# Eight-choice feed-forward: units masked through TensorE's sum ahead of the relu, logits three tiles ahead, loops written out

### What is the reference?

```python
def _L2_ffn_ref(x, m1, m2, mb, w1, w2, b2):
    ...
    lr = xf @ m1
    mask_logits = jnp.einsum('bl,lxy->bxy', lr, m2) + mb
    quant_mask = jnp.argmax(mask_logits, axis=-1)
    ...
    w = w1p[j, quant_mask]
    mid = jnp.einsum('ai,aji->aj', xf, w)
    relu = jax.nn.relu(mid)
    v = w2p[j, quant_mask]
    res = jnp.einsum('ai,aij->aj', relu, v) + b2
...
x = x + jnp.tanh(g_ffn[2]) * _L2_ffn_ref(_layernorm(x, axis=-1), ...)
```

### What does the change do?

The pick now writes a tile `miss` in the rounded type: 0 where a unit is picked, negative where not. TensorE multiplies it by the identity times 2^100 (`far`) and adds the units onto it in the same bank, so that the relu gives 0 for every unit that is not picked; keep is gone, and the relu writes `hidc` itself. The logits are issued three tiles ahead and apart from the units; `miss` has two buffers of its own. The residual sum is split into `result` and `add`, with two halves of `tmp`. Loops over tiles are written out, so that addresses are constants.

```diff
+        def units(t):
+            g, c = divmod(t, TPG)
             pe.wait_ge(s["lrT"], past["lrT"] + g + 1)
+            at_least(pe, s["eq"], t - 1, past["eq"])
+            pe.matmul(k.bank[2 + t % 2][:, :], k.lrT[g % 2][:, c * P:(c + 1) * P], k.m2, start=True, stop=True)\
+                .then_inc(s["logits"], 1)
+
+        def middle(t):
+
+            g, c = divmod(t, TPG)
+            pe.wait_ge(s["picked"], past["picked"] + t + 1)
             at_least(pe, s["hid"], t - 1, past["hid"])
-            pe.matmul(k.bank[2 + c % 2][:, :], k.lrT[gp][:, c * P:(c + 1) * P], k.m2, start=True, stop=True)\
-                .then_inc(s["logits"], 1)
-            pe.matmul(k.bank[4 + c % 2][:, :], k.hT[gp][:, c * P:(c + 1) * P], k.w1c, start=True, stop=True)\
+            pe.matmul(k.bank[4 + t % 2][:, :], k.far, k.miss[t % 2], start=True, stop=False)
+            pe.matmul(k.bank[4 + t % 2][:, :], k.hT[g % 2][:, c * P:(c + 1) * P], k.w1c, start=False, stop=True)\
                 .then_inc(s["mid"], 1)
...
+        front(0)
+        low_rank(0)
+        for t in range(3):
+            units(t)
+        middle(0)
+        for t in range(TILES):
+            g, c = divmod(t, TPG)
+            turn(t)
+            if c == 0 and g + 1 < GROUPS:
+                front(g + 1)
+            if t + 3 < TILES:
+                units(t + 3)
+            if t + 1 < TILES:
+                middle(t + 1)
+            if c == 0 and g + 1 < GROUPS:
+                low_rank(g + 1)
+            multiply(t)
...
+        def relu(t):
             act.wait_ge(s["mid"], past["mid"] + t + 1)
-            at_least(act, s["hid"], t - 1, past["hid"])
-            act.activation(k.relu[c % 2][:, :], k.bank[4 + c % 2][:, :], ACT.Relu).then_inc(s["relu"], 1)
...
+        turned(0)
+        low_rank(0)
+        relu(0)
+        for t in range(TILES):
+            g, c = divmod(t, TPG)
+            turned_hidden(t)
+            if c == 0 and g + 1 < GROUPS:
+                turned(g + 1)
+            if t + 1 < TILES:
+                relu(t + 1)
+            if c == 0 and g + 1 < GROUPS:
+                low_rank(g + 1)
...
-        def largest(t, c):
+        def largest(t):
 
             dve.wait_ge(s["logits"], past["logits"] + t + 1)
-            dve.tensor_reduce(k.top[:, 0:D1], blocks(k.bank[2 + c % 2][:, :]), AX_X, ALU.max)
-            dve.drain()
-            dve.tensor_tensor(blocks(k.eq[c % 2][:, :]), blocks(k.bank[2 + c % 2][:, :]),
-                              k.top[:, 0:D1].unsqueeze(2).broadcast_to([P, D1, D2]), ALU.is_equal)
-            dve.drain().then_inc(s["eq"], 1)
-
-        def peak(t, c):
+            at_least(dve, s["picked"], t - 1, past["picked"])
+            dve.tensor_reduce(k.top[:, 0:D1], blocks(k.bank[2 + t % 2][:, :]), AX_X, ALU.max)
+            dve.drain()
+            dve.tensor_tensor(blocks(k.eq[t % 2][:, :]), blocks(k.bank[2 + t % 2][:, :]),
+                              k.top[:, 0:D1].unsqueeze(2).broadcast_to([P, D1, D2]), ALU.is_equal).then_inc(s["eq"], 1)
+
+        def peak(t):
 
             dve.wait_ge(s["ranked"], past["ranked"] + t + 1)
-            dve.tensor_reduce(k.top[:, 16 + 8 * (c % 2):24 + 8 * (c % 2)], blocks(k.eq[c % 2][:, :]), AX_X, ALU.max)\
+            dve.tensor_reduce(k.top[:, 16 + 8 * (t % 2):24 + 8 * (t % 2)], blocks(k.eq[t % 2][:, :]), AX_X, ALU.max)\
                 .then_inc(s["peak"], 1)
 
-        def keep(t, c):
-
-            dve.wait_ge(s["picked"], past["picked"] + t + 1)
-            dve.wait_ge(s["relu"], past["relu"] + t + 1)
-            at_least(dve, s["pT"], t - 1, past["pT"])
-            dve.scalar_tensor_tensor(out=k.hidc[c % 2][:, :], in0=k.eq[c % 2][:, :], scalar=0.0,
-                                     in1=k.relu[c % 2][:, :], op0=ALU.is_equal, op1=ALU.mult).then_inc(s["hid"], 1)
-
-        def add(t, c):
-            dve.drain()
+        def result(t):
             dve.wait_ge(s["out"], past["out"] + t + 1)
-            x = k.X[:, bass.ds(t, 1), :]
-            dve.scalar_tensor_tensor(out=k.tmp[:, 0:P], in0=k.bank[7 - 6 * (c % 2)][:, 0:P], scalar=k.gates[:, 6:7], in1=k.b2c,
-                                     op0=ALU.mult, op1=ALU.add)
+            dve.scalar_tensor_tensor(out=k.tmp[:, t % 2 * P:(t % 2 + 1) * P], in0=k.bank[7 - 6 * (t % 2)][:, 0:P],
+                                     scalar=k.gates[:, 6:7], in1=k.b2c, op0=ALU.mult, op1=ALU.add)
             dve.drain().then_inc(s["X"], 1)
-            dve.tensor_tensor(x, x, k.tmp[:, 0:P].unsqueeze(1), ALU.add)
-
-        def prologue():
-            layer_stats(dve, k, 0, s["stats"])
-            normalise(0)
-            largest(0, 0)
-            layer_stats(dve, k, 1, s["stats"])
-            peak(0, 0)
-            largest(1, 1)
-            keep(0, 0)
-            normalise(1)
-            peak(1, 1)
-
-        def body(g, gp, first, last):
-            for c in range(TPG):
-                t = g * TPG + c
-                if c < 2 or not last:
-                    largest(t + 2, c % 2)
-                if c < 3 or not last:
-                    keep(t + 1, (c + 1) % 2)
-                if c > 0 or not first:
-                    add(t - 1, c + 1)
-                if c < 2 or not last:
-                    peak(t + 2, c % 2)
-                if c == 1 and not last:
-                    layer_stats(dve, k, g + 2, s["stats"])
-                elif c == 2 and not last:
-                    normalise(g + 2)
-
-        run_groups(dve, prologue, body, lambda: add(TILES - 1, 1))
+
+        def add(t):
+            x = k.X[:, t, :]
+            dve.tensor_tensor(x, x, k.tmp[:, t % 2 * P:(t % 2 + 1) * P], ALU.add)
...
+        dve.tensor_scalar(k.far, CONST(k.const, "ident"), 2.0 ** 100, None, ALU.mult).then_inc(s["f2_far"], 1)
+        layer_stats(dve, k, 0, s["stats"])
+        normalise(0)
+        largest(0)
+        layer_stats(dve, k, 1, s["stats"])
+        peak(0)
+        largest(1)
+        normalise(1)
+        peak(1)
+        largest(2)
+        peak(2)
+        for t in range(TILES):
+            g, c = divmod(t, TPG)
+            if t + 3 < TILES:
+                largest(t + 3)
+            if t >= 1:
+                result(t - 1)
+            if c == 1 and g + 2 <= GROUPS:
+                layer_stats(dve, k, g + 2, s["stats"])
+            elif c == 2 and g + 2 <= GROUPS:
+                normalise(g + 2)
+            if t + 3 < TILES:
+                dve.wait_ge(s["ranked"], past["ranked"] + t + 4)
+            if t >= 1:
+                add(t - 1)
+            if t + 3 < TILES:
+                peak(t + 3)
+        result(TILES - 1)
+        add(TILES - 1)
...
             pool.wait_ge(s["peak"], past["peak"] + t + 1)
...
-            pool.tensor_tensor(eq, eq, top, ALU.subtract).then_inc(s["picked"], 1)
...
+            at_least(pool, s["mid"], t - 1, past["mid"])
...
+            pool.tensor_tensor(k.miss[t % 2].rearrange("p (j y) -> p j y", j=D1), eq, top, ALU.subtract)\
+                .then_inc(s["picked"], 1)
...
-        self.relu = [ffn("relu0"), ffn("relu1")]
+        self.miss = [rounded(n, "work", F2_BUF.at[n][0], GT) for n in ("miss0", "miss1")]
+        self.far = rounded("far", "work", F2_BUF.at["far"][0], P)
```

More of the change, by code:

```diff
@@ L1536, in __init__ @@
             {n: GROUPS + 1 for n in ("stats", "rstd", "xn")} | {n: GROUPS for n in ("lnT", "hT", "lr", "lrT")}
-            | {n: TILES for n in ("logits", "mid", "eq", "ranked", "peak", "picked", "relu", "hid", "pT", "hidT", "out",
-                                  "X")})
+            | {n: TILES for n in ("logits", "mid", "eq", "ranked", "peak", "picked", "hid", "pT", "hidT", "out", "X")}
+            | {"f2_far": 1})
     def tensor(self, pe):
@@ L1542, in tensor, with front @@
         ident = CONST(k.const, "ident")
-        def front(n, np_):
+        def front(n):
             pe.wait_ge(s["xn"], past["xn"] + n + 1)
@@ L1549, in front, with low_rank, turn @@
             last.then_inc(s["lnT"], 1)
+        def low_rank(n):
             pe.wait_ge(s["hT"], past["hT"] + n + 1)
-            pe.matmul(k.bank[0][0:DL, :], k.m1, k.hT[np_][:, :], start=True, stop=True).then_inc(s["lr"], 1)
-        def units(t, c, gp, g):
+            pe.matmul(k.bank[0][0:DL, :], k.m1, k.hT[n % 2][:, :], start=True, stop=True).then_inc(s["lr"], 1)
+        def units(t):
+            g, c = divmod(t, TPG)
             pe.wait_ge(s["lrT"], past["lrT"] + g + 1)
+            at_least(pe, s["eq"], t - 1, past["eq"])
[4 more added lines that the diff above has]
+            pe.wait_ge(s["picked"], past["picked"] + t + 1)
             at_least(pe, s["hid"], t - 1, past["hid"])
-            pe.matmul(k.bank[2 + c % 2][:, :], k.lrT[gp][:, c * P:(c + 1) * P], k.m2, start=True, stop=True)\
-                .then_inc(s["logits"], 1)
-            pe.matmul(k.bank[4 + c % 2][:, :], k.hT[gp][:, c * P:(c + 1) * P], k.w1c, start=True, stop=True)\
+            pe.matmul(k.bank[4 + t % 2][:, :], k.far, k.miss[t % 2], start=True, stop=False)
```

(83 more changed lines are left out.)

### What does the profiler show before the change?

The page is one execution under the profiler, slowest core; times in us unless marked ns, Lnnn a source line. Parts: engine busy times, 40 slices in busy tenths (PEclk is TensorE's granted clock), DMA queues, the critical chain, the costliest instruction groups (busy, mean ns, idle before and its releaser), DMA issues.

```text
span 2077.2 us, 40097 instructions
## 1 busy us (share of the span) xinstructions
PE 1634.8 (79%) x13714; PEld 1204.5 (58%) x13714; DVE 1333.4 (64%) x3503; ACT 741.6 (36%) x1317; POOL 498.3 (24%) x609
## 2 busy tenths in 40 slices
PE   5998688979999997997189076777799710999998
PEld 3666255557888884666067043444466610888887
DVE  4776477767667766887133276777688784566564
ACT  2554144432333323663045041222366300444443
POOL 3231233310000002431500613434343206011111
PEclk9999699989999998997589597878899755999999
DMA  2041000000000000041021220000000002100000
GB/s 99 12 144 61 0 2 2 1 1 1 1 0 0 0 0 21 18 166 61 38 66 38 60 62 1 1 0 0 21 17 7 10 0 83 45 9 8 10 9 8
DMA packets 36963, 56.22 MB, mean 27 GB/s; under 512 B 3382, under 2 KB 28345, under 8 KB 35648
## 3 DMA queue, kind: packets, MB, share of 16 engines
q1 hardware_dynamic: 32032, 44.79, 6.6%
q0 software_dynamic: 4768, 9.25, 1.4%
HBM read 38.36 MB, written 15.99 MB: 26 GB/s over the span
## 4 chain that ended last, share of the span: by engine, by line
PE 57%; DVE 17%; issue 9%; DVEq 6%; POOL 5%; ACT 3%; DMA 2%; POOLq 1%; ACTq 0%; SPq 0%
PE psum L1051 4%; PE psum L221 4%; PE psum L1890 3%; PE psum L209 3%; PE psum L197 3%; PE psum L118 3%; PE psum L1847 2%; PE psum L1846 2%; PE psum L191 2%; PE psum L1848 2%; PE psum L119 2%; PE psum L120 2%; PE psum L248 2%; DVE psum L433 2%; DVEq L432 2%
## 5 line engine op out<-in xcount | busy, mean ns | idle before, releaser
L601 POOL TENSOR_TENSOR rstd<-veps,minus_half 128x4 f32<-128x4 f32 x62 | 62.7, 1011 | 600.6 <-DVE veps L594 295.9
L431 DVE TENSOR_REDUCE top<-psum 128x16 f32<-128x1024 f32 x128 | 156.1, 1220 | 53.2 <-PE psum L197 52.9
L555 POOL TENSOR_SCALAR work<-work,const,zero 128x512 f32<-128x512 f32 x240 | 186.7, 794 | 0.0
L364 ACT ACTIVATE work<-psum 128x1024 f32<-128x1024 f32 x128 | 131.3, 1026 | 151.3 <-DVE psum L433 150.4
L357 ACT ACTIVATE work<-psum 128x512 f32<-128x512 f32 x256 | 138.9, 595 | 115.3 <-PE psum L209 114.9
L433 DVE TENSOR_TENSOR psum<-psum,top 128x1024 f32<-128x1024 f32 x128 | 157.8, 1233 | 9.9 <-issue 0.4
L221 PEld LDWEIGHTS psum<-Vblk,work 128*64 128x64 f32 x4096 | 130.5, 138 | 41.7 <-issue 22.5
L197 PE MATMUL psum<-work 64*64 64x512 f32 x1024 | 148.0, 651 | 5.1 <-issue 3.2
L221 PE MATMUL psum<-Vblk,work 128*64 128x64 f32 x4096 | 146.6, 225 | 5.4 <-DVE work L445 5.2
L209 PEld LDWEIGHTS psum<-const,work 128*128 128x128 f32 x1024 | 116.1, 143 | 59.5 <-issue 48.9
L1090 ACT ACTIVATE work<-psum 128x512 f32<-128x512 f32 x128 | 75.7, 597 | 195.9 <-PE psum L120 195.0
(11 more groups left out here) (379 smaller groups left out, 3466.3 us busy)
## 6 DMA issues: line engine op xcount, KB each, us to landing
work<-ctx_t_dram SPq DMA_DIRECT2D x32, 256.0 KB, 2.8
arena_b<-f_w_dram SPq DMA_DIRECT2D x2, 2048.0 KB, 11.1
arena_a<-f_w_dram SPq DMA_DIRECT2D x2, 1984.0 KB, 19.6
arena_a<-f_w_dram SPq DMA_DIRECT2D x2, 1536.0 KB, 12.4
mixed_dram<-blank SPq DMA_DIRECT2D x3, 900.0 KB, 10.1
arena_b<-mixed_dram SPq DMA_DIRECT2D x3, 900.0 KB, 7.4
work<-f_b_dram SPq DMA_DIRECT2D x1, 2560.0 KB, 10.7
X<-x_dram SPq DMA_DIRECT2D x1, 2048.0 KB, 12.8
```

The costliest lines, as they stand in the source:

```text
L431: dve.tensor_reduce(top, sc, AX_X, ALU.max)
L555: last = pool.tensor_scalar(k.Kblk[gp][:, :, h, :], src, CONST(k.const, "head")[:, h:h + 1], k.zero[:, 0:1], ALU.mult, ALU.add)
```

### How fast was the old version?

| what | us |
|---|---|
| median of 3 runs (2076.48 to 2078.77) | 2076.48 |
| the profiled execution | 2079.32 |
| its span | 2077.2 |
| TensorE busy (share of the span) | 1634.8 (79%) |
| VectorE busy | 1333.4 (64%) |
| ScalarE busy | 741.6 (36%) |
| GpSimd busy | 498.3 (24%) |

### Faster or slower?

Change in run time: -3.3%.

The changed kernel takes 2007.89 us (median of 4 runs, 2007.64 to 2008.28); the kernel before, on the same chip, 2077.55. The ratio is 0.9665, 95% interval 0.9648 to 0.9681: 3.35% or about 70 us less, where 26 us were predicted. The profiled execution took 2008.28 us, its span is 2006.4.

What follows compares the result with a forecast made beforehand. TensorE, at 5.0 us a tile, was taken as the bound; with mutual waiting 5.2 instead of 6.0 over 32 tiles gave 26 us less, prologue cost and constant addresses cancelling: 2050 us, 8 in 10 between 2036 and 2066.

Steps and rivals of the forecast that it cites:

- TensorE waits for VectorE's masking: Ahead of the logits, TensorE's largest wait, 21.2 of 22.6 us, is for the masking on VectorE, which the change deletes.
- TensorE needs 5.0 us a tile, with the clock as granted: In the tile loop, TensorE's 4.5 us a tile plus the mask's product make about 5.0 us, the slower of two.
- VectorE and GpSimd go round once a tile, in 4.7 us: In the tile loop, their ring takes 4.1 us; stats and normalising on two tiles of four make it about 4.7.
- The masking costs VectorE 1.61 us: In each tile, the masking takes 1.61 us of VectorE; deleting it leaves VectorE about 3.7 us a tile.
- The mask's product costs 0.40 to 0.47 us: On TensorE, one added product of 512 columns in the rounded type a tile, 0.40 to 0.47 us.
- The third tile's logits cost 2 us in the prologue: Ahead of the tile loop, issuing a third tile's logits costs perhaps 2 us.
- Written-out loops bring about 2 us: Constant addresses give back about as much as the third tile's logits cost in the prologue, perhaps 2 us.
- The way to the other side, units that wait for GpSimd's pick: Mask ahead of relu: units wait, TensorE's clock falls to 1.2 GHz, 6.3 us a tile, about 2086 us; slower 0.05.

### Why the prediction had the direction right and the size wrong

The forecast was 26 us less, and 70 came. The main cause of the outcome: the change takes the masking off VectorE, where it held 1.61 us of every tile, of which only 0.68 was work. It started just behind GpSimd's rank, the multiply of the tie break, and waited out the rest of it. In the new order with loops written out, and with VectorE's drain ahead of its signal to GpSimd as before, the kernel took 2057.6 us with the masking on VectorE and 2011.5 with it on TensorE, 46 us apart; without the drain 2023.4 and 2007.9, 15.5 us apart. (With the masking on VectorE the units were issued two tiles ahead, as before the change.) The new order with its written-out loops brings most of the rest: with masking and drain kept it took the kernel from 2076 to 2057.6 us. It is also what lets the mask stand ahead of the relu: with the logits two tiles ahead instead of three the changed kernel took 2048.3 us, 40 us more. The parts lean on each other and can't be added up. Together they leave TensorE next to nothing to wait for, and its clock stays at 1.00. What sets the tile now is the ring of VectorE and GpSimd, 4.0 us: in the loop VectorE waits for logits 2.4 us in all, and the chain that ended last runs over these two engines. TensorE's 3.8 us are close behind.

- **TensorE waits for VectorE's masking.** Right, but not all of it is the masking's length. The wait ahead of the logits fell from 22.6 to 0.7 us, and it is 0.7 as well in the new order with masking and drain left on VectorE: there the wait stands ahead of the turn and is 46.3 us. The deletion removes that one.
- **TensorE needs 5.0 us a tile, with the clock as granted.** This step failed, and it kept the forecast at 26 us. The clock of the stage before, 0.83, was taken as given, but it was a result of the very waits that the change removes. With useless products put into those waits the kernel before ran its tile loop at 1.00. After the change TensorE was busy for 114.2 of 120 us at 1.00, about 30 tiles, so 3.8 us a tile. The prediction had counted 4.1 us at full clock itself, but used it only for its way to the slower side. With 4.1 or 3.8 here, its 4.7 us for the ring of VectorE and GpSimd would have set the time: 32 x 1.3 = 42 us less, about 2035.
- **VectorE and GpSimd go round once a tile, in 4.7 us.** The ring is real, and mis-sized. The changed kernel's VectorE starts its search for the largest logits at these times:

```profile
1327.88 0.68 DVE L1661 TENSOR_REDUCE top<-psum 128x8 f32<-128x512 f32 x1
...
1332.36 0.68 DVE L1661 TENSOR_REDUCE top<-psum 128x8 f32<-128x512 f32 x1
...
1336.73 0.67 DVE L1661 TENSOR_REDUCE top<-psum 128x8 f32<-128x512 f32 x1
...
1340.36 0.68 DVE L1661 TENSOR_REDUCE top<-psum 128x8 f32<-128x512 f32 x1
...
1343.99 0.68 DVE L1661 TENSOR_REDUCE top<-psum 128x8 f32<-128x512 f32 x1
```

Plain tiles take 3.63 us and the two with stats and normalising 4.48 and 4.37, on average 4.03 and not 4.7. In these tiles VectorE never waits for logits, so this is the ring's own time. The parts were added end to end, 0.45 us for the residual sum and 0.8 for the peak, where back-to-back operations start 0.20 and 0.60 us apart. With 4.0 us a tile in place of 5.2 the sum would have been 32 x 2.0 = 64 us and the time about 2012, close to what came.
- **The masking costs VectorE 1.61 us.** Right as a duration in the profile, and wrong as a price. It was 0.68 us of work and 0.93 of waiting for GpSimd. Without the drain that stood between the marking of the largest logits and its signal to GpSimd, the masking starts 0.09 us before the mark ends instead of 0.28 us behind it, ahead of GpSimd's rank. In the kernel before, taking out that drain alone brings the masking to 0.72 us on average and saves 27 us. The diff takes this drain out too, and the prediction did not price it; once the masking is gone, that is worth 2.5 us in the tile loop.
- **The mask's product costs 0.40 to 0.47 us.** A little low. In the changed kernel's tile loop, at a clock of 1.00, the units' product starts 0.33 or 0.34 us after it in half of the tiles and 0.63 or 0.64 in the other half, 0.49 us on average; its records are 0.50 us and 0.80 us long.
- **The third tile's logits cost 2 us in the prologue.** They did not. The first turn starts 19.0 us after the stage's first operation (1252.7 to 1271.7), before it was 21.2 (1255.4 to 1276.6). With the logits two tiles ahead instead of three it is 19.0 too (1255.0 to 1274.0), so the third tile's logits cost nothing there.
- **Written-out loops bring about 2 us.** Right in size: alone they took the kernel before to a ratio of 0.9982, 1.5 to 6 us less.
- **The way to the other side, units that wait for GpSimd's pick.** The mechanism is real: with two tiles of lookahead the mask's product waited 31.1 us in all and 40 us went. With three the wait is 6.5 us. TensorE's clock did not fall to its lower level for most tiles in either: it was 0.90 and 1.00.

### What carries over to other kernels?

A granted clock below 1.00 in a stage whose matmul engine waits may be a result of the waits, and then it is not a price to carry over: work out the stage with the waits gone at full clock as well, and let the next engine's ring set the time. When a VectorE operation of two SBUF inputs takes more than twice its shortest duration, look at what GpSimd started just ahead of it; an earlier signal may give back much of what removing the operation would (here 34 us of 50 in the new order). A step put ahead of a chain may need one more tile of lookahead; here 40 of 70 us hung on it. And an engine that waits for a signal should wait just ahead of the first operation that needs it.

### What was not expected of the hardware?

- VectorE's masking of 128 x 512 took 0.68 us when it started 0.17 us ahead of GpSimd's multiply and 1.64 us when it started 0.17 us behind; GpSimd's multiply then took 1.27 us, and 1.65 when it came second.
- One explicit drain between the marking and its signal put VectorE's masking 0.37 us later in the timelines (0.28 us behind the mark's end, and 0.09 ahead of it without) and moved the whole kernel by 27 and 34 us, because it decided that race once a tile.
- 56 more products on TensorE (112 instructions, 45.4 us of modelled busy time) went with a granted clock of 1.00 instead of 0.83 in the tile loop and a kernel 0.4% faster (0.3 to 0.6).
